# A mixture-of-experts layer whose last 16 tiles add their rows straight to the output, with the table of sums copied before them

**Trace summary.** One profiled execution on the slowest core, in us unless ns is written; L12 is line 12 of the kernel. 1 busy time (PEld: TensorE's weight loads), 2 busy tenths in 40 slices (PEclk: granted clock), 3 DMA queues, 4 the chain that ended last, 5 costly groups with the idle time before them and its releaser, 6 DMA issues.

```text
span 1011.3 us, 13585 instructions
## 1 busy us (share of the span) xinstructions
PE 746.0 (74%) x4027; PEld 442.1 (44%) x4027; DVE 524.2 (52%) x1069; ACT 360.5 (36%) x912; POOL 284.9 (28%) x268
## 2 busy tenths in 40 slices
PE   0351222645868889888999958997779999999992
PEld 0340111331323333533455413774457776667772
DVE  6163665668778675658787732552423333333320
ACT  0121343371546735354654545121112222322220
POOL 0113454753856614000100061106211111121111
PEclk9965555776879999989999977998799999999996
DMA  8598888797854016989300033858569999999943
GB/s 264 190 296 293 276 313 279 266 296 211 247 177 136 3 46 183 335 270 335 142 17 28 2 126 127 283 177 262 166 193 308 294 300 294 290 300 302 292 135 93
DMA packets 136205, 216.12 MB, mean 214 GB/s; under 512 B 10357, under 2 KB 102058, under 8 KB 135978
## 3 DMA queue, kind: packets, MB, share of 16 engines
q1 hardware_dynamic: 114808, 150.78, 46.8%
q0 software_dynamic: 16784, 61.51, 19.5%
q10 hardware_dynamic: 4546, 3.08, 1.0%
HBM read 160.87 MB, written 56.37 MB: 215 GB/s over the span
## 4 chain that ended last, share of the span: by engine, by line
PE 50%; DVE 7%; issue 3%; ACT 2%; another core or an unknown queue 0%; ACTq 0%; DVEq 0%; POOLq 0%
PE psum L1465 14%; PE psum L1481 13%; PE psum L1406 5%; PE psum L1420 4%; PE psum L1472 3%; DVE arena L1707 3%; PE psum L1236 3%; PE psum L1249 2%; PE psum L1369 1%; ACT arena L1159 1%; PE psum L1358 1%; PE psum L1456 1%; PE psum L1425 1%; PE psum L1258 1%; PE psum L1242 1%
## 5 line engine op out<-in xcount | busy, mean ns | idle before, releaser
L1159 ACT ACTIVATE arena<-psum 128x512 f32<-128x512 f32 (+3 forms) x384 | 171.5, 492 | 148.6 <-PE psum L1425 102.7
L1707 DVE TENSOR_REDUCE arena<-psum 128x2 f32<-128x1024 f32 (+2 forms) x192 | 176.1, 955 | 57.6 <-PE psum L1242 43.7
L1208 ACT ACTIVATE arena<-psum,b_cols 128x128 f32<-128x128 f32 x312 | 84.7, 382 | 273.7 <-PE psum L1472 260.2
L1481 PE MATMUL psum<-arena 128*128 128x256 f32 x624 | 148.6, 394 | 13.0 <-issue 7.0
L1465 PE MATMUL psum<-arena 128*128 128x512 f32 x312 | 146.0, 612 | 7.8 <-issue 7.7
L1420 PE MATMUL psum<-arena 99*128 99x512 bf16 (+3 forms) x384 | 118.2, 343 | 23.7 <-ACT arena L1159 13.4
L1008 POOL DMA_INDIRECT results<-arena,home x39 | 61.1, 1567 | 261.9 <-DVE arena L2030 198.2
L1481 PEld LDWEIGHTS psum<-arena 128*128 128x128 f32 x624 | 120.9, 199 | 30.8 <-issue 14.5
L1236 PE MATMUL psum<-arena 96*128 96x512 bf16 (+3 forms) x384 | 107.9, 347 | 34.3 <-DVE arena L1707 16.7
L2011 DVE COPY arena<-psum 128x1024 f32<-128x1024 f32 x39 | 47.8, 1225 | 113.7 <-PE psum L1465 102.5
L1465 PEld LDWEIGHTS psum<-arena 128*128 128x128 f32 x312 | 58.3, 197 | 67.7 <-issue 67.7
(11 more groups left out here) (208 smaller groups left out, 928.6 us busy)
## 6 DMA issues: line engine op xcount, KB each, us to landing
arena<-L_ffn_W SPq DMA_DIRECT2D x78, 1024.0 KB, 5.7
pairs_x<-zeros SPq DMA_DIRECT2D x4, 4160.0 KB, 24.6
arena<-qk_rows SPq DMA_DIRECT2D x16, 768.0 KB, 9.2
table<-arena SPq DMA_DIRECT2D x20, 384.0 KB
qk_rows<-arena SPq DMA_DIRECT2D x16, 384.0 KB, 6.0
arena<-pairs_x SPq DMA_DIRECT2D x39, 130.0 KB, 4.9
qk_rows<-arena SPq DMA_DIRECT2D x16, 256.0 KB, 6.2
padded<-arena SPq DMA_DIRECT2D x2, 1328.0 KB
```

The source lines that it names most:

```text
L1159: nc.scalar.activation(probs[at % 2][h][:, q0:512], banks[turn % SCORE_BANKS][:, q0:512], ACT.Exp, scale=DH ** -0.5).then_inc(exp_done, 1)
L1208: ins = nc.scalar.activation(hidden_t[:, f], banks[3 + f // 4][:, (f % 4) * P:(f % 4 + 1) * P], ACT.Relu, bias=b1_cols[:, bass.ds(e, 1), f])
L1481: ins = t_.matmul(banks[5][:, 0:D], hidden_t[:, f], w2_slot[u][:, f], start=f == 0, stop=f == FC - 1)
L1707: return v.reduce_max(part[:, 2 * pair:2 * pair + 2, qb], psum[:, first:first + 2, 0:keys], AX_X)
```

**Timings so far.**

| what | value |
|---|---|
| median of three runs | 1013.45 us (1011.1 to 1014.74) |
| profiled execution, its own time | 1013.08 us |
| its span | 1011.3 us |
| TensorE, VectorE, ScalarE, GpSimd busy | 74%, 52%, 36%, 28% |
| granted TensorE clock, mean | 0.872 |
| starts of the first product of two neighbouring late tiles | 946.61 and 954.60 us |

**Task.**

```python
logits = flat_x @ W_router + b_router            # 2048 tokens, 8 experts
top_vals, top_idx = jax.lax.top_k(logits, 2)
...
for e in range(8):
    expert_mask = jnp.any(top_idx == e, axis=-1)
    h = jax.nn.relu(flat_x @ W1[e] + b1[e])      # 256 -> 1024
    y = h @ W2[e] + b2[e]                        # 1024 -> 256
    w = router_weights[:, e] * expert_mask
    final_output = final_output + y * w[:, None]
x = x + final_output
```

**Change tried.** The late list is made in two parts. Its last 16 tiles (23 to 38) are taken from those that have 128 rows of one expert: the counts always leave at least 25 full tiles in all, nine of which are early. The 14 tiles 9 to 22 hold what is left. When the sums of tiles 0 to 22 are stored, `results` is copied to the output, from SyncE's queue behind the loads of its turn 26; the adds of tiles 23 to 38 go to the output itself, the first of them after the copy. The indices of these tiles are computed with a subtraction of 128 in place of a maximum, so VectorE's loop is split in two.

```diff
+LAST_TILES = -(-(2 * NB * S - E * (P - 1)) // P) - EARLY_TILES      # 16
+FIRST_LAST = SLOT_TILES - LAST_TILES                                # 23
+MIXED_LOOPS = (FIRST_LAST - EARLY_TILES - 2) // SLOTS               # 4
+COPY_BEHIND = FIRST_LAST + SLOTS                                    # 26
...
                     load_x(t)
                     load_w1(t)
                     load_w2(t - 1)
+                if t == COPY_BEHIND:
+                    sp.wait_ge(y_stored, 16 * FIRST_LAST)
+                    sp.dma_start(out.rearrange("b s d -> (b s) d"), results[P:P + NB * S]).then_inc(copied, 16)
             load_w2(SLOT_TILES - 1)
+            sp.wait_ge(copied, 16)
             sp.wait_ge(y_stored, 16 * SLOT_TILES)
-            sp.dma_start(out.rearrange("b s d -> (b s) d"), results[P:P + NB * S]).then_inc(all_out, 16)
-            sp.wait_ge(all_out, 16)
...
                 if t:
                     pool_hold(y_stored, 16 * t)
-                g_.indirect_dma_start(results, bass.IndirectOffsetOnAxis(ap=home[:, t:t + 1], axis=0), y_tile[t % SLOTS],
+                if t == FIRST_LAST:
+                    pool_hold(copied, 16)
+                g_.indirect_dma_start(results if t < FIRST_LAST else out.rearrange("b s d -> (b s) d"),
+                                      bass.IndirectOffsetOnAxis(ap=home[:, t:t + 1], axis=0), y_tile[t % SLOTS],
                                       None, compute_op=ALU.add).then_inc(y_stored, 16)
...
             def late_tiles():
+                def jump(need):
+                    tt(JUMP[:, 0:E - 1], USED[:, 1:E], USED[:, 0:E - 1], ALU.subtract)
+                    tt(JUMP, JUMP, need, ALU.subtract)
+
+                ts(ex[:, 2], ex[:, 0], 1.0 / P, ALU.mult)
+                floor(FULL, ex[:, 2], ex_i[:], ex[:, 4])
+                tt(FULL, FULL, USED, ALU.subtract)
+                running(CUM, FULL)
+                jump(FULL)
+                listed(FIRST_LAST, LAST_TILES, CUM, JUMP, USED[:, 0:1])
+                ts(CUM, CUM, float(LAST_TILES), ALU.min)
+                tt(USED, USED, CUM, ALU.add)
+                tt(USED[:, 1:E], USED[:, 1:E], CUM[:, 0:E - 1], ALU.subtract)
                 ts(ex[:, 2], ex[:, 0], float(P - 1), ALU.add, 1.0 / P, ALU.mult)
                 floor(NEED, ex[:, 2], ex_i[:], ex[:, 4])
                 tt(NEED, NEED, USED, ALU.subtract)
                 running(CUM, NEED)
-                tt(JUMP[:, 0:E - 1], USED[:, 1:E], USED[:, 0:E - 1], ALU.subtract)
-                tt(JUMP, JUMP, NEED, ALU.subtract)
-                listed(EARLY_TILES, SLOT_TILES - EARLY_TILES, CUM, JUMP, USED[:, 0:1])
+                jump(NEED)
+                listed(EARLY_TILES, FIRST_LAST - EARLY_TILES, CUM, JUMP, USED[:, 0:1])
                 dve.sem_inc(tiles_ready, 1)
...
-            def x_out(t, u):
+            def x_out(t, u, last=False):
...
-                                       in1=const("partition"), op0=ALU.add, op1=ALU.max).then_inc(x_taken, 1)
+                                       in1=const("rows" if last else "partition"), op0=ALU.add,
+                                       op1=ALU.subtract if last else ALU.max).then_inc(x_taken, 1)
...
-            with dve.Fori(0, LOOPS) as it:
-                for k in range(SLOTS):
-                    t, n = t0 + 1 + k, it * SLOTS
-                    h_out(n + t)
-                    x_out(n + (t + 1), (t + 1) % SLOTS)
-                    y_out(n + (t - 1), (t - 1) % SLOTS)
+            for first, end in ((0, MIXED_LOOPS), (MIXED_LOOPS, LOOPS)):
+                with dve.Fori(first, end) as it:
+                    for k in range(SLOTS):
+                        t, n = t0 + 1 + k, it * SLOTS
+                        h_out(n + t)
+                        x_out(n + (t + 1), (t + 1) % SLOTS, first > 0)
+                        y_out(n + (t - 1), (t - 1) % SLOTS)
```

More of the change, by code:

```diff
@@ L117 @@
                ("lap_mid", P), ("lap_first", P), ("lap_last", P), ("lap_prev", P), ("lap_next", P),
-               ("experts", E), ("tiles", SLOT_TILES), ("column", D), ("ones", P), ("partition", 1)]
+               ("experts", E), ("tiles", SLOT_TILES), ("column", D), ("ones", P), ("partition", 1), ("rows", 1)]
 CONST_AT, CONST_W = {}, 0
@@ L146, in constants @@
         "partition": p[:, None],
+        "rows": np.full((P, 1), P),
     }
@@ L460, in build @@
         base_stored = sem("base_stored")
-        all_out = sem("all_out")
+        copied = sem("copied")
         block = ctx.enter_context(nc.Block())
@@ L2064, in _ @@
                 if t + 1 < SLOT_TILES:
-                    x_out(t + 1, (t + 1) % SLOTS)
+                    x_out(t + 1, (t + 1) % SLOTS, True)
                 y_out(t - 1, (t - 1) % SLOTS)
```

**Outcome.** Run time stayed within half a per cent, up by 0.38%.

The changed kernel takes 1014.39 us (median of 42 runs), the kernel before 1011.28 us (42 runs). The ratio is 1.0038, with a 95% interval from 1.0021 to 1.0055: slower by 3.8 us, between 2.1 and 5.6. The ratio is of the means and leaves out one execution of the changed kernel in the slow state, over 1.5% above its fastest; the medians alone are 3.1 us apart. The profiled execution took 1011.91 us, 2.5 us under its median, and has a span of 1010.1 us at a mean granted clock of 0.880 (0.872 before). Its span alone would suggest a gain; the stages have to be compared one by one.

What follows compares the result with a forecast made beforehand. The prediction took the closing copy and TensorE's stall behind VectorE's late list as the touched places of the path that sets the end: 1013.45 - 8.9 + 5.9 = 1010.4 us, 1010.2 with small tail savings; range 1006 to 1014.5.

Steps and rivals of the forecast that it cites:

- The tail: End of kernel: the output copy, 8.8 us from issue to landing, ends the span; removing it saves about 8.9 us.
- The list: VectorE's late list: 19 new steps (4.0 us) and a second listing (1.9 us) lengthen it and TensorE's stall by 5.9 us.
- The first product behind the idle time: TensorE's first product after the late-list stall, 6.55 us before: a longer stall makes it no worse.
- The middle: Copy of about 9 us ahead of the weight loads, queue waiting some 2 us, fits into the 15 us of lead left.
- the strongest way to the other side: Middle: copy delays weights beyond their lead, TensorE waits about 5 us, giving 1015 us; slower overall had chance 0.14.
- The second loop on VectorE: VectorE's split loop over the tiles: costs little, as its work has over 2 us of slack per tile.

**Why the prediction was wrong.**

**What decided.** The change was forecast to make the kernel faster by 3.2 us, 1010.2 us with a range to 1014.5, and it made it slower by 3.8 us (2.1 to 5.6). The main cause is that VectorE's list of the late tiles costs 5.9 us more on the path, while the tail gave back only 3.1 us of the 8.9 that its copy seemed to be worth. In two pairs of traces the two together give +2.5 and +3.0 us, inside the measured interval. (The second pair is a second trace of the changed kernel and one of the kernel before with one unused column of constants more, which made no difference to its time.) That the measured median, 1014.39 us, lies just inside the forecast range is luck: the forecast started from 1013.45 us, the median of three executions, where 42 gave 1011.28.

**The tail, where it failed.** The step was: the span ends with the copy, 8.8 us from issue to landing; take the copy out of the end and 8.9 us go. The copy did go, and its landing had been the last wait of SyncE (8.2 us). But beside it GpSimd was running its closing DRAIN, 9.57 us long, which in the trace before ended at 1007.70, 3.6 us ahead of the end. A DRAIN is the last instruction of each engine's program before all engines meet, and the kernel ends when they have met. With the copy gone GpSimd's ends last: from the last add to the end it was 12.9 us before and 9.6 after, and SyncE's closing wait for the other engines grew from 0.2 to 5.4 us. The 3.3 us won and these 5.4 are together the 8.7 that the forecast counted: its copy had the right size, and the work beside it was left out. Two runs tie the end to the DRAIN and not to the landing of the add. When GpSimd waited for the last landing before it ended, its DRAIN began 3.9 us behind the last add, took 7.79 us, and the end moved from 9.6 to 11.9 us behind the add. With the last add left out, the time was 7.0 us below the changed kernel's, and the DRAIN behind the add of the tile before it still ended 0.2 us ahead of the span.

The Trainium skill has a sentence on what a DRAIN is, in "PSUM — Partial Sum Buffer", section Engine vs sequencer instructions: "drain waits for the engine to go fully idle". The trace agrees for VectorE, whose DRAIN ended 0.05 us behind its last multiply, and for the first 1.8 us of GpSimd's 9.57, in which the add was still being issued. What the other 7.8 us are, neither the page nor a trace here says.

**The list, where it held.** The forecast was 19 new steps of 0.21 us and two listings of 2.5 us each for one of 3.2, in all 5.9 us (these terms add up to 5.8), on TensorE's idle time one for one. The steps took 3.8 us and the listings 2.6 us each. From VectorE's copy of the hidden rows ahead of the list to its copy of the next tile's columns behind it, it was 7.74 us before and 13.57 us after, and 7.52 and 13.39 in a second pair of traces: 5.9 us. The start of the next product moved by as much against that first copy. The idle time of TensorE, which the forecast used as the measure, grew by 5.35 us in the first pair, to 11.25, and by 1.9 in the second, from 4.49 to 6.41, where TensorE was still at work beside the list: the idle time is what the list leaves over, not what it costs. The first product behind the idle time was forecast to be no slower. It was 6.55 us before and 5.18 after, and 5.17 and 6.52 in the second pair; that is TensorE's clock, granted at its lower level (0.50) from 719.70 to 725.50 us before and already at 1.00 from 727.90 us after, with no relation to the length of the idle time in these four traces.

**The middle, where it held.** The forecast was that a copy of 9 us, with 2 us of standing queue, fits into the lead of the weights. It took 9.7 us and the queue stood for 5.7, and a load behind it needed 12.4 us to land, yet the chain of waits around it is unbroken work of TensorE at 7.98 us a tile. From the list's end to the last add, less the two products that the clock stretches, it is 265.9 to 266.1 us before, after and with the copy left out; that last kernel took 1017.67 us, no less than with the copy. TensorE waiting about 5 us for weights, the strongest way to the other side that was named, didn't happen. The copy did slow the adds, which wasn't thought of: ten of them waited for the landing of the one before, and they had caught up before the end. The second loop on VectorE left no mark either.

**What stays open.** Four variants measured more than their parts add up to, as ratios to the kernel before: with the two-part list alone 1.0125 where the parts give 1.0057, with GpSimd waiting at the end 1.0119 for 1.0050, with the constant set on VectorE 1.0076 for 1.0027, without the copy 1.0062 for 1.0027. In the traces the work from the late list on agrees with the parts, and the work ahead of it ends at any point within 12 us from one execution to the next. The wider constants, all that the change loads or computes there, make no difference: alone on the kernel before they measured 0.9992 (0.9958 to 1.0026). Whether a build has an offset of its own of some microseconds ahead of the late tiles wasn't settled. About 1 us of the changed kernel's 3.8 may be of that kind; its interval doesn't need it.

**What to carry to other kernels.**

Before a tail is priced, look for what runs beside it: each engine's closing records, not only the wait that ended last. Here a gain of 8.9 us was capped at 3.3 by an engine that had ended 3.6 us before the end. Price added work by the path through the engine that does it, from one fixed event to the next: the idle time of the engine that waits for it grew by 5.35 us in one pair of traces and by 1.9 in another, for the same 5.9. And a copy moved off the end must be paid for in work that doesn't lie on the path; 29 small dependent steps on VectorE, 0.2 us each, while TensorE stood idle for them, cost more than the tail gave.

**What the runs showed of the hardware.**

In these kernels, each of which ends GpSimd's work with an indirect DMA, GpSimd's closing DRAIN takes 7.8 us from the time its last work is done, even with that DMA landed (7.79 us); begun beside the issue of the DMA it shows as 9.57 us, the same in the kernel before and the changed one. The other engines' DRAINs end with their last work: VectorE's took 0.39 us beside its last multiply, and SyncE's, with nothing left to wait for, 0.007 us. A kernel whose GpSimd ends with something else wasn't run. The Trainium skill, in "VectorE: DVE Perf Modes", section The DRAIN you can't avoid, speaks of DRAINs of about 12 ns, constant, on all five engines, at the start and end of a kernel. That fits the 7 to 10 ns of four engines at the start of this kernel and SyncE's 7 ns at its end; GpSimd's took 174 ns at the start, and at the end it is hundreds of times longer. The measurement decides.

Adds issued behind the 2 MB copy stayed late for some 90 us: the one at 886.48 us waited for the copy, and most of the next ones for the landing of the one ahead, until 985 us. They were issued 6.1 to 9.4 us apart and landed 5.3 to 8.6 us behind their issue up to 980 us, where one that met idle queues at the end landed in 3.9 us. Before, between the same weight loads, the adds from 884 to 981 us landed in 3.7 to 6.2 us; why they took longer behind the copy wasn't looked into.
